# A graph layer with feed-forward experts: 288 gathered chunks and 7 dense tiles in place of 300 and 6, low one-hots on ScalarE, and a list schedule by ranks

**Profiler page.** The page is one execution under the profiler, slowest core; times in us unless marked ns, Lnnn a source line. Parts: engine busy times, 40 slices in busy tenths (PEclk is TensorE's granted clock), DMA queues, the critical chain, the costliest instruction groups (busy, mean ns, idle before and its releaser), DMA issues.

```text
span 433.6 us, 7573 instructions
## 1 busy us (share of the span) xinstructions
PE 378.2 (87%) x2385; PEld 295.0 (68%) x2385; DVE 251.7 (58%) x998; ACT 153.9 (35%) x326; POOL 307.7 (71%) x312
## 2 busy tenths in 40 slices
PE   6998669499999999779999999898979868689794
PEld 5786439378878898558778886776858544465572
DVE  6899988687437999623248956324344342432532
ACT  3675225131422545024116443321343323134621
POOL 7777787777777787777777877777777777776000
PEclk9999677789999999989999999999998988969956
DMA  7987485444445344433433243434334343433000
GB/s 229 353 224 233 104 263 139 100 105 90 110 109 127 87 89 123 121 110 104 127 110 100 83 125 104 130 108 130 102 101 132 103 127 107 124 110 104 30 2 24
DMA packets 51204, 53.12 MB, mean 123 GB/s; under 512 B 29518, under 2 KB 41306, under 8 KB 51162
## 3 DMA queue, kind: packets, MB, share of 16 engines
q0 software_dynamic: 14400, 39.34, 31.7%
q1 hardware_dynamic: 32794, 9.73, 9.8%
q10 hardware_dynamic: 3968, 3.54, 2.5%
HBM read 46.10 MB, written 6.48 MB: 121 GB/s over the span
## 4 chain that ended last, share of the span: by engine, by line
POOL 54%; PE 19%; issue 17%; DVE 6%; ACT 3%; DMA 1%; POOLq 0%; DVEq 0%; ACTq 0%
POOL rows L804 51%; PE hid_ps L1181 4%; POOL rows L788 3%; PE window_ps L1081 2%; PE tok_ps L1230 2%; PE agg_ps L1117 2%; PE tok_ps L1228 1%; PE build_ps L1026 1%; PE mid_ps L1167 1%; PE hid_ps L1190 1%; DVE stats L1319 1%; DVE row_stats L1455 1%; PE agg_ps L1026 1%; PE hid_ps L1194 1%; DMA gnn_wt_sb<-in_gnn_wt 1%
## 5 line engine op out<-in xcount | busy, mean ns | idle before, releaser
L804 POOL DMA_INDIRECT rows<-normalised_rows,src_all x264 | 267.6, 1014 | 80.5 <-issue 80.5
L1145 PE MATMUL agg_ps<-xn_all,dense 128*128 128x256 f32 (+1 forms) x300 | 70.5, 381 | 0.0
L1145 PEld LDWEIGHTS agg_ps<-xn_all,dense 128*128 128x128 f32 (+1 forms) x300 | 55.0, 188 | 9.9 <-issue 2.5
L1081 PE MATMUL window_ps<-rows,select 128*32 128x256 f32 x600 | 43.1, 415 | 9.1 <-DMA rows<-normalised_rows,src_all 6.8
L943 ACT ACTIVATE h<-hid_ps,b_sb 128x256 f32<-128x256 f32 (+3 forms) x84 | 32.8, 443 | 47.5 <-PE hid_ps L1181 47.5
L1181 PE MATMUL hid_ps<-xt,ew_sb 128*128 128x256 f32 (+3 forms) x224 | 48.3, 362 | 1.1 <-ACT h L943 1.1
L788 POOL DMA_INDIRECT rows<-in_x,src_first x36 | 37.7, 1046 | 11.1 <-issue 10.4
L1181 PEld LDWEIGHTS hid_ps<-xt,ew_sb 128*128 128x128 f32 x224 | 39.1, 195 | 7.7 <-issue 2.5
L1081 PEld LDWEIGHTS window_ps<-rows,select 128*32 128x32 f32 x600 | 19.1, 117 | 27.3 <-issue 16.0
L889 ACT ACTIVATE windows<-window_ps 128x256 f32<-128x256 f32 (+1 forms) x26 | 10.0, 383 | 67.4 <-PE window_ps L1081 66.8
L1513 DVE TENSOR_TENSOR select<-slots,rel 128x384 f32<-128x384 f32 (+1 forms) x26 | 14.0, 539 | 34.1 <-PE window_ps L1081 33.8
(11 more groups left out here) (171 smaller groups left out, 589.8 us busy)
## 6 DMA issues: line engine op xcount, KB each, us to landing
rows<-normalised_rows,src_all POOLq DMA_INDIRECT x264, 2.8
x_sb<-in_x SPq DMA_DIRECT2D x6, 512.0 KB, 6.9
normalised_rows<-xn_all ACTq DMA_DIRECT2D x6, 512.0 KB
out<-y SPq DMA_DIRECT2D x10, 256.0 KB
records<-in_rec SPq DMA_DIRECT2D x156, 1.5 KB
rows<-in_x,src_first POOLq DMA_INDIRECT x36, 3.0
ew_sb<-in_ew SPq DMA_DIRECT2D x1, 512.0 KB
x_sb<-in_x SPq DMA_DIRECT2D x2, 256.0 KB
```

The lines of the kernel that those rows point to most:

```text
L804: pool.indirect_dma_start(rows[:, b % RING * BATCH + pos, :], None, table[:, :], bass.IndirectOffsetOnAxis(ap=src_all[:, c:c + 1], axis=0) ...
L1081: last = pe.matmul(window_ps[SLOT * g:SLOT * (g + 1), 0:D], select[:, b % RING, j, :], rows[:, b % RING * BATCH + pos, :], start=(i == 0), ...
L1145: last = pe.matmul(dense_ps[0:r, t * D:(t + 1) * D], dense[:, h, t * P:t * P + r], xn_all[:, h, :], start=(h == 0 and t == 0), stop=(h == ...
```

**Timings so far.**

| | before |
|---|---|
| median of 3 runs | 432.26 us (432.13 to 434.53) |
| profiled execution: its time, its span | 435.38 us, 433.6 us |
| PE busy | 378.2 us (87%), 2385 instructions |
| DVE busy | 251.7 us (58%), 998 instructions |
| ACT busy | 153.9 us (35%), 326 instructions |
| POOL busy | 307.7 us (71%), 312 instructions |
| mean granted TensorE clock | 0.923 of full speed |
| chain that ended last | POOL 54%, PE 19%, issue 17%, DVE 6%, ACT 3%, DMA 1% |

**Computes.**

```python
def reference(x, src, dst, edge_weight, W, b, ...):      # x 3125x256 f32, 50000 edges, dst sorted
    h = layernorm(x)
    agg = segment_sum(h[src] * edge_weight[:, None], dst, num_segments=3125)
    x = x + einsum('ni,oi->no', agg, W) + b
    h = layernorm(x)
    shared = relu(relu(h @ sW1 + sb1) @ sW2 + sb2) @ sW3 + sb3          # 256-256-128-256
    all_out = [relu(relu(h @ eW1[e] + eb1[e]) @ eW2[e] + eb2[e]) @ eW3[e] + eb3[e] for e in range(4)]
    gates = softmax(h @ gW + gb)                                        # 256-128-64-256 per expert
    topv, topi = top_k(gates, 2)
    return x + shared + sum(all_out[topi] * softmax(topv))
```

**Change tried.** The lower part shrinks to 2272 nodes (17 tiles and 96 nodes) with 288 chunks, and the dense part grows to 853 nodes: three pairs of tiles and a unit D3 of 85 nodes in one tile, so 7 dense tiles and 173 windows in place of 6 and 153, and 25 batches in place of 26. The low one-hots of a group of four windows are made on ScalarE, as relu(1 - |lo - iota|), four activations and one over all. The record loads of two blocks are issued ahead of the table's wait, and the weights and x's shifted tiles right behind it. The list schedule takes the units in a fixed order, five open at once, by ranks; it counts ScalarE's table loads and a slower TensorE after a wait.

```diff
 
 
 MARGIN = 28
-HALF = P // 2
-G_TILES = 18
-G_NODES = G_TILES * P + HALF
+REST = 96
+G_TILES = 17
+G_NODES = G_TILES * P + REST
 G_CHUNKS = -(-(G_NODES + MARGIN) // STEP)
 SLOT = 32
 TRIPLE = 3
@@ -61,16 +61,16 @@
 BLOCK = 16
 STEPS_A, STEPS_B, LOOK = 7, 8, 12
 THRESH = STEPS_A * STEPS_B
-PADDED = 408
+PADDED = 424
 FAR = 1.0e6
 
 Unit = namedtuple("Unit", "kind i tile T tok at")
 
 GATHERED = [Unit("G", 0, 0, 1, P, 0)]
 GATHERED += [Unit("G", i, 2 * i - 1, 2, PAIR, (2 * i - 1) * P) for i in range(1, 9)]
-GATHERED += [Unit("G", 9, 17, 1, P, 17 * P), Unit("G", 10, G_TILES, 1, HALF, G_TILES * P)]
-DENSE = [Unit("D", v, G_TILES + 1 + 2 * v, 2, min(PAIR, N_NODES - G_NODES - v * PAIR), G_NODES + v * PAIR)
-         for v in range(3)]
+GATHERED += [Unit("G", 9, G_TILES, 1, REST, G_TILES * P)]
+DENSE = [Unit("D", v, G_TILES + 1 + 2 * v, 2, PAIR, G_NODES + v * PAIR) for v in range(3)]
+DENSE += [Unit("D", 3, N_TILES - 1, 1, N_NODES - G_NODES - 3 * PAIR, G_NODES + 3 * PAIR)]
 WINDOWS = [-(-u.tok // WIN) for u in DENSE]
 LOADED = [-(-n // GROUP) * GROUP for n in WINDOWS]
 REC0 = [sum(LOADED[:v]) for v in range(len(DENSE))]
@@ -140,11 +140,24 @@
     return [(w, t0 // BLOCK) for w, t0, _ in BLOCKS].index((v, g * GROUP // BLOCK))
 
 
-OPEN, BANKS = 3, 2
-NEAR, BEHIND, HURRY, FIRST = .05, .5, 4.0, 1
-BUILD, MULT, LATE = .4, 7, 25
-EARLY = 2
-STATS_BEHIND = 1
+BANKS = 2
+EARLY, FORE = 2, 2
+STATS_BEHIND = 3
+
+
+
+UNIT_ORDER = "G0 G1 G2 D0 G3 G4 D1 G5 G6 D2 G7 G8 G9 D3"
+RANKS = {"open": 5, "near": 0.05, "behind": 0.38, "dve_behind": 0.62, "act_behind": 0.7,
+         "hurry": 0, "batch": -0.17, "rawturn": -1.89, "rawlin": -1.8, "merge": 0.82,
+         "windows": -1.42, "built": 3.25, "rowstd": -0.45, "rawxt": 2.48, "rawout": -2.75,
+         "low": 6.78, "select": 4.61, "select_late": 9.1, "place": 1.2, "records": 8.18,
+         "onehot": 6.79, "rowstats": 1.92, "rowshifts": 1.84}
+BUILD_RANKS = (0.35, -0.15, -5.1, 3.99)
+MULT_RANKS = (15.01, 6.32, 4.02, 16.87)
+GATHER_US = 1.285
+COLD_AFTER, COLD = 1.9, 3.5
+TABLE_OF = {"std": "std", "rowstd": "std", "ex": "ex", "gex": "ex"}
+TABLE_LOAD = 1.35
...
 
 
     lag = {"pe": 0.35, "act": 0.12, "dve": 0.12, "sp": 2.2}
-    free = {"pe": 36.5, "act": 38.5, "dve": 40.0, "sp": 39.0}
+    free = {"pe": 38.5, "act": 40.6, "dve": 42.0, "sp": 53.0}
     order = {e: [] for e in free}
-    done, units, left = {("load", 0): 26.0, ("records", 0): 33.5, ("select", 0): 38.0, ("place", 0): 38.5}, [], {}
+    held, cold = "std", 0.0
+    done, units, left = {("load", 0): 26.0, ("load", 1): 40.0, ("records", 0): 33.5, ("select", 0): 38.0, ("place", 0): 38.5}, [], {}
     done.update({("begin", v): 28.5 for v in range(1, len(DENSE))})
     done.update({("onehot", k): 35.0 + 1.5 * k for k in range(EARLY)})
+    done.update({("low", k): 36.0 + 2.5 * k for k in range(EARLY)})
     open_units = []
-    waiting = {"G": list(GATHERED), "D": list(DENSE)}
-    nxt = {"batch": 0, "windows": 0, "select": 1, "place": 1, "build": 0, "built": 0, "onehot": EARLY,
-           "records": 1, "mult": 0, "load": 1, "store": 0, "rowstats": 1, "rowstd": 1, "rowshifts": 1,
+    named = {f"{u.kind}{u.i}": u for u in GATHERED + DENSE}
+    waiting = [named[name] for name in UNIT_ORDER.split()]
+    nxt = {"batch": 0, "windows": 0, "select": 1, "place": 1, "build": 0, "built": 0, "onehot": EARLY, "low": EARLY,
+           "records": 1, "mult": 0, "load": FORE, "store": 0, "rowstats": 1, "rowstd": 1, "rowshifts": 1,
...
                 freed = at("batch", b - RING) if b >= RING else 0.0
                 if before is None or freed is None:
                     return None
-                gathered[b] = max(before, freed) + 1.305 * batch_size(b)
+                gathered[b] = max(before, freed) + GATHER_US * batch_size(b)
...
-            ("act", "std", 1.6, lambda: needs(of("residual"))),
+            ("act", "std", 0.3, lambda: needs(of("residual"))),
             ("dve", "route", 0.6, lambda: None if of("l1a") is None else of("l1a") - 1.85 * half),
-            ("act", "ex", 1.5, lambda: needs(of("route"))),
...
         if engine == "pe":
             if b < N_BATCHES:
                 row = land(b) and land(b) + 2.8
-                offer(needs(at("select", b), row, at("windows", b - 1) if b else 0.0), FIRST, ("batch", b), 1.6)
+                offer(needs(at("select", b), row, at("windows", b - 1) if b else 0.0), RANKS["batch"], ("batch", b), 1.6)
             if k < len(GROUPS):
                 v, _ = GROUPS[k]
-                offer(needs(at("onehot", k), at("built", k - BANKS) if k >= BANKS else 0.0,
-                            at("residual", DENSE[v - 1]) if v and k % BANKS else 0.0), BUILD, ("build", k), 1.1)
+                offer(needs(at("onehot", k), at("low", k), at("built", k - BANKS) if k >= BANKS else 0.0,
+                            at("residual", DENSE[v - 1]) if v and k % BANKS else 0.0), BUILD_RANKS[v], ("build", k), .27 * min(GROUP, WINDOWS[v] - GROUPS[k][1] * GROUP))
             if nxt["mult"] < len(mults):
                 v, h = mults[nxt["mult"]]
                 offer(needs(at("built", last_build[v]), at("residual", DENSE[v - 1]) if v else 0.0),
-                      MULT, ("mult", v, h), 0.865 * DENSE[v].tok / PAIR)
...
             if i < len(GROUPS):
                 v, g = GROUPS[i]
                 offer(needs(at("build", i), at("mult", v - 1, HI - 1) if v and g == 0 else 0.0),
-                      1, ("built", i), 0.62)
+                      RANKS["built"], ("built", i), 0.62)
+            i = nxt["low"]
+            if i < len(GROUPS):
+                offer(needs(at("build", i - RING) if i >= RING else 0.0, at("records", block_of(*GROUPS[i]))),
+                      RANKS["low"], ("low", i), 1.75)
...
                           at("rowshifts", i) if i < RAW_BATCHES else 0.0)
                 if t is not None and (i < RAW_BATCHES or land(i) is not None):
-                    hurry = i < RAW_BATCHES or max(t, free["dve"]) > land(i) - HURRY
-                    offer(t, 3 if hurry else 8, ("select", i), 1.16)
+                    hurry = i < RAW_BATCHES or max(t, free["dve"]) > land(i) - RANKS["hurry"]
+                    offer(t, RANKS["select" if hurry else "select_late"], ("select", i), 1.16)
...
             i = nxt["onehot"]
             if i < len(GROUPS):
                 offer(needs(at("build", i - RING) if i >= RING else 0.0, at("records", block_of(*GROUPS[i]))),
-                      5, ("onehot", i), 1.55)
+                      RANKS["onehot"], ("onehot", i), 1.0)
             r = nxt["rowstats"]
             if r < RAW_BATCHES:
-                offer(needs(at("onehot", r * STATS_BEHIND), land(r)), 4, ("rowstats", r), 4.8)
...
     def offers(engine):
-        out = fixed(engine)
+        out, behind = fixed(engine), RANKS.get(engine + "_behind", RANKS["behind"])
         for rank, u in enumerate(open_units):
             for step in left[u]:
                 if step[0] == engine:
                     ready = step[3]()
                     if ready is not None:
-                        out.append((ready, -1.0 if u == GATHERED[-1] else rank * (BEHIND if engine == "pe" else 0.1),
+                        out.append((ready, rank * behind + (RANKS["merge"] if step[1] == "merge" else 0.0),
                                     (step[1], u), step[2]))
                     if engine == "pe" or step[1] not in ("h1a", "h1b", "h1", "ex", "gex"):
                         break
         return out
-    def can_open(u):
-        if u.kind == "G":
-            return needs(placed(batches_of(u)), at("place", batches_of(u)[-1]))
-        return at("mult", u.i, HI - 1)
-
-    while any(waiting.values()) or open_units or nxt["store"] < len(units):
-        if len(open_units) < OPEN:
-            ready = [(can_open(waiting[kind][0]), kind) for kind in "DG" if waiting[kind]]
-            ready = [(t + (LATE if kind == "D" else 0.0), kind) for t, kind in ready
-                     if t is not None and t <= min(free[e] for e in ("pe", "act", "dve")) + 1.0]
-            if ready:
-                u = waiting[min(ready)[1]].pop(0)
-                units.append(u)
-                open_units.append(u)
-                left[u] = unit_steps(u)
+    while waiting or open_units or nxt["store"] < len(units):
+        while waiting and len(open_units) < RANKS["open"]:
+            u = waiting.pop(0)
+            units.append(u)
+            open_units.append(u)
+            left[u] = unit_steps(u)
         best = None
         for engine in free:
-            found = [(max(r, free[engine]), rank, item, took) for r, rank, item, took in offers(engine)]
+            found = [(max(r, free[engine] + (TABLE_LOAD if TABLE_OF.get(item[0], held) != held else 0.0)),
+                      rank, item, took) for r, rank, item, took in offers(engine)]
             if found:
                 begin = min(f[0] for f in found)
-                pick = min((f for f in found if f[0] <= begin + NEAR), key=lambda f: (f[1], f[0]))
```

(101 more changed lines are left out.)

**Forecast.** The prediction took GpSimd's gathers and TensorE to bound the kernel: the gathers' side gave 414 us, while TensorE's 393 us busy plus 30 idle, less some 4 for the clock, gave the forecast 419 us, range 409 to 430.

**Outcome.** The edit saved 2.8% of the run time.

The changed kernel takes 422.21 us (median of 10 runs, 417.86 to 425.31), the kernel before in 10 runs 433.56 us (431.23 to 435.24). The ratio is 0.9719, 95% interval 0.9679 to 0.976: faster by 2.8%. The profiled execution has a span of 420.2 us, 13.4 us less than before. In this and the following results the ratios and their intervals leave out executions over 1.5% above the fastest of the same kernel, while the medians are of all.

A forecast was written before the change was run, and what follows sets the result against it.

The forecast's parts named there:

- The split: GpSimd's gather queue: 12 gathers fewer at a pitch of 1.25 to 1.32 us, 15 to 16 us less.
- strongest way to the other side: TensorE: low one-hots delay ScalarE's copies, waits do not shrink, 393 + 55 makes about 445 us; chance of slower 0.06.
- The relief of GpSimd by VectorE: GpSimd's gathers: low one-hots leave VectorE (26.2 us); if it slows gathers, 2 to 5 us more come off.
- TensorE's added products: TensorE: dense tile 11.8 us, 20 more windows 5.9, about 3 given back; 14 to 15 us more, near 393 busy.
- the clock's share: TensorE: less idle raises the granted clock, 0.79 and 0.78 in two gappy stretches; some 4 us less.
- Idle time: TensorE: idle shrinks from 55 to some 30 us through VectorE's relief, five open units, late dense unit and list.
- The new list and load order: TensorE's waits: five open units and a list counting table loads should help idle shrink from 55 to some 30 us.
- The cost on ScalarE: ScalarE: about 44 x 1.8 = 77 us on top of 153.9, at most 0.36 us per 128x128 activation, below 60%.
- The fear that its blocks would hold up TensorE: ScalarE to TensorE: each block of 1.8 us of low one-hots can hold up a hand-over.

**Why the time came out near the forecast, and why the reasons did not.**

The main cause of the measured gain, 2.8% (433.6 to 422.2 us), is one of the change's four parts: the low one-hots moved from VectorE to ScalarE. With that part alone the kernel took 421.0 us (ratio 0.9735, 0.9666 to 0.9804), and its last gather started at 386.4 us in place of 399.1. With the other three parts (the split, the ranks of the list and the load order) and the one-hots left on VectorE it took 430.3 us (ratio 0.986, 0.982 to 0.991), so the parts do not add up: those three are worth 1.4% without the move and nothing beside it. With either split and either list, the four kernels with the one-hots on ScalarE took 421.0 to 423.3 us (a fifth, with the new list and the old load order, took 453.6 us for a reason of its own), and the three with them on VectorE as before took 430.3 to 439.6 us. The forecast was 419 us, 409 to 430, so the total was right, but it was put together from the wrong parts, and that it came out so near is in part luck.

**The split (12 gathers fewer for one dense tile more) was to be the main term, 15 to 16 us of gathers.** The step failed. The gathers did end earlier for it, by 13.3 us with the new schedule and 13.5 us with the old one, but the time did not move: 422.2 us with 288 chunks, 422.2 us with 300, all else as changed. On the kernel before, the split alone made it slower, 439.6 us (ratio 1.010, 1.005 to 1.015). The tail behind the last gather takes back what the gathers give. Between the changed kernel with the old split and with the new one it grew from 34.6 to 44.9 us, and TensorE's busy time from 369.7 to 381.4 us. The forecast had that work (14 to 15 us) in its sum, and as its strongest way to the other side that TensorE's waits do not shrink, with 445 us. That is what the split alone did, with 385.4 us busy and 55 us idle in a span of 440.5 us. But the forecast gave as the reason that the low one-hots on ScalarE would delay its copies, and the runs show the reverse: with the new split and the old list, moving the one-hots to ScalarE took TensorE's idle time from 55.1 to 39.6 us.

**The relief of GpSimd by VectorE was to let the last gather start 2 to 5 us earlier; with the one-hots moved alone it was 12.7 us.** This term was mis-sized. It was read from the gap between a mean gather of 1.014 us and one of 0.95 us at the end. Over 300 gathers that gap is about 20 us; the sum over the timeline gives 20.8 us, and 8.9 us with the low one-hots on ScalarE. Putting them back on VectorE in the changed kernel made the last gather start 13.5 us later, at 388.8 us, and cost 8 us of time (430.3 us). The gathers of the kernel before show how they are held up, in the timelines of VectorE and GpSimd (start, duration):

```profile
62.44 0.69 DVE L1565 TENSOR_TENSOR low_1h<-iota,lo_f 128x512 f32<-128x512 f32 x1
63.04 0.67 DVE L1569 TENSOR_TENSOR high_node<-high_1h,node_1h 128x500 f32<-128x500 f32 x1
63.63 0.55 DVE L1513 TENSOR_TENSOR select<-slots,rel 128x384 f32<-128x384 f32 x1
64.22 0.56 DVE L1517 TENSOR_TENSOR select<-select,w_all 128x384 f32<-128x384 f32 x1
```
```profile
61.37 0.94 POOL L804 DMA_INDIRECT rows<-normalised_rows,src_all  x1 [0.30 <-issue]
62.62 2.39 POOL L804 DMA_INDIRECT rows<-normalised_rows,src_all  x1 [0.30 <-issue]
65.31 0.95 POOL L804 DMA_INDIRECT rows<-normalised_rows,src_all  x1 [0.30 <-issue]
```

Four instructions with two tensors from SBUF stand back to back from 62.44 to 64.78 us, and the gather that begins among them lasts until 65.01 us, 2.39 us in place of 0.95. In the changed kernel the pair of one-hots is broken up, and a long run of statistics, with one input, leaves the gathers alone:

```profile
64.20 0.68 DVE L1607 TENSOR_TENSOR high_node<-high_1h,node_1h 128x500 f32<-128x500 f32 x1
64.80 4.01 DVE L1494 BATCH_NORM_STATS2 row_stats<-rows 128x6 f32<-128x256 f32 x12
```
```profile
64.16 0.95 POOL L820 DMA_INDIRECT rows<-normalised_rows,src_all  x1 [0.31 <-issue]
65.41 0.95 POOL L820 DMA_INDIRECT rows<-normalised_rows,src_all  x1 [0.30 <-issue]
66.66 0.95 POOL L820 DMA_INDIRECT rows<-normalised_rows,src_all  x1 [0.30 <-issue]
```

The Trainium skill, page "SBUF — State Buffer", section "Who interferes with whom", says that a VectorE instruction with two SBUF inputs contends with a GpSimd instruction that reads SBUF. The gather reads its indices from src_all in SBUF, and the 2.39 us agree. So does the run that made the same one-hots on VectorE from one tensor and a scalar: VectorE was busy 6.3 us more, and the gathers' excess fell from 20.8 to 15.8 us and the time by 0.75%, to 431.3 us. The same section says that a VectorE instruction with at most one SBUF input, outside its two-port modes, does not contend; beside the 4.01 us of statistics every gather took 0.95 us.

All gathers taken one by one say the same. Of the 265 of the kernel before that begin after 50 us, 172 had a VectorE instruction with two tensors in their first 0.95 us, and these hold all 16.7 us of excess; the 93 others have 0.0 us. With the one-input one-hots it was 14.7 us on 172 and none on 91, with the one-hots on ScalarE 7.1 us on 167 and 0.2 us on 96.

**The earlier gathers are not the whole gain; hand-overs from VectorE to TensorE go with it.** With one-input one-hots the last gather started 5.5 us earlier and the time fell by about 3 us; with the one-hots on ScalarE these were 12.7 and about 13 us. That run also shortened the tail, from 34.5 to 31.4 us, with VectorE busy 17.5 us less than before (234.2 against 251.7 us). Two waits of TensorE in the kernel before (what waited, for what, total us, times, longest):

```profile
PE window_ps L1081 <- DMA rows<-normalised_rows,src_all: 6.8, 4, 4.2
PE tok_ps L1218 <- DVE mix_t L1720: 6.7, 6, 4.8
```

and the second of them with the one-hots on ScalarE:

```profile
PE tok_ps L1242 <- DVE mix_t L1742: 2.6, 3, 1.9
```

The first, for gathered rows, is gone both with the one-hots on ScalarE and with the one-input ones. TensorE's waits for VectorE, summed over the execution, went from 25.5 to 15.4 us in the one and up to 30.1 us in the other, and TensorE's idle time from 55.4 to 44.0 and to 53.9 us. So the gathers' share looks the smaller one. How the 13 us divide between the hold-up of gathers and hand-overs that come sooner is not settled: both move together when an instruction leaves VectorE.

**TensorE's added products were sized well; the clock's share was not.** Leaving out 23 products of the last dense tile took 10.8 us from its busy time, 0.47 us each as forecast. The new split added 11.7 us of busy time under the new list (369.7 to 381.4 us) and 7 us under the old one (373.8 to 380.8 us); 14 to 15 were forecast. Some 4 us were to come back by a higher granted clock. With the old split and all else as changed TensorE was busy for 369.7 us in place of 378.2, 8.5 us less for the same 2385 instructions, at a mean granted clock of 0.948 in place of 0.923; that the clock is all of it is not shown. In the changed kernel the clock is 0.959, and busy time is 381.4 us, not 389 or 393. Idle time was to fall from 55 to 30 us; it fell to 38.8. Too high a busy time and too low an idle time cancelled, which is luck. And TensorE's work is not the sole limit: those 10.8 us brought 4.3 us.

**The new list and load order were to turn the freed time into speed.** With the low one-hots on ScalarE they gave nothing that shows: 422.2 us against 423.3 with the new split, 422.2 against 421.0 with the old one. With the one-hots on VectorE and the new split they were worth 9 us (430.3 against 439.6 us). So with the one-hots on VectorE they make good what the split costs and a little more, and add nothing once the one-hots have left VectorE. On the kernel before, with the old split, they were not timed. With the old load order the list came out so that ScalarE stood 7.2 us before a one-hot whose records VectorE had not unpacked, and the kernel took 453.6 us.

**The cost on ScalarE was about right.** 77 us were forecast (44 blocks of 1.8 us are 79), 54.8 + 27.4 = 82.2 us measured, and ScalarE is busy for 54% of the span, below the 60% forecast. A 128x128 activation was to take at most 0.36 us and took 0.395 us on average, but the four of a block overlap. The fear that its blocks would hold up TensorE came true only a little in the changed kernel:

```profile
PE agg_ps L1173 <- ACT low_1h L899: 2.0, 1, 2.0
```

With the one-hots moved alone the one such wait was 3.5 us.

**What to carry to other kernels.**

Where GpSimd issues gathers without a pause, compare a gather's mean with its shortest and multiply the gap by their number before the work is divided anew: here 20 us hid in 64 ns each, and one VectorE instruction a group was 12 us of it. Work moved here from a saturated queue to a nearly saturated engine bought nothing, even though the queue then ended 13 us sooner; look at how long the tail behind it becomes. When a change has several parts, time each alone and take each out of the whole: one part by itself gave what all four gave, and the split by itself cost 1%.

**What the runs showed of the hardware that was not expected.**

- A gather of 128 rows takes 0.95 us on GpSimd, and in the kernel before up to 2.39 us where VectorE runs two-input instructions back to back. Beside the 128x500 product of 0.67 us without that for the low one-hots, 46 gathers of the changed kernel took 1.02 us on average, and over half of them stayed within 0.02 us of 0.95; beside both, 29 gathers of the kernel before took 1.35 us on average, from 0.95 to 2.39 us.
- Two inputs against one: 153 one-input instructions of 0.30 us (33.8 us) disturbed the gathers less than 39 two-input ones of 0.67 us (26.2 us) did, by 5.0 us of excess, with VectorE's order the same.
- TensorE's granted clock was 0.79 before in the stretch from 40 to 80 us, where TensorE is idle for a quarter of the time, and 1.00 in the four stretches of 40 us where it is busy for over 38 (from 120, 200, 240 and 280 us). Over the span it went from 0.923 to 0.959, and busy time rose by only 3 us, though the new split by itself had added 7 to 12 us of it.
